# A decoder layer's feed-forward: transposing quantised int8 rows as 16-bit pairs

**Trace summary.** The page is one execution under the profiler, slowest core; times in us unless marked ns, Lnnn a source line. Parts: engine busy times, 40 slices in busy tenths (PEclk is TensorE's granted clock), DMA queues, the critical chain, the costliest instruction groups (busy, mean ns, idle before and its releaser), DMA issues. The chain is left out here.

```text
span 1460.3 us, 30018 instructions
## 1 busy us (share of the span) xinstructions
PE 1394.7 (96%) x10322; PEld 1113.3 (76%) x10322; DVE 977.3 (67%) x1953; ACT 810.1 (55%) x2099; POOL 500.5 (34%) x802
## 2 busy tenths in 40 slices
PE   6899999999999998879999999999996999999998
PEld 5788888888888886469999999999984455555553
DVE  5455565655666554358677767776764889889895
ACT  3566666666666666344444344434431666666665
POOL 5677777777777775200000100010000111111110
PEclk9899999999999999979999999999998999999998
DMA  7666766666666667177755665566425311221111
GB/s 217 160 146 166 182 163 162 167 167 167 167 167 167 163 168 213 43 212 204 232 176 184 219 198 168 181 222 200 155 95 177 112 65 65 73 78 65 65 65 44
DMA packets 110376, 220.43 MB, mean 151 GB/s; under 512 B 12832, under 2 KB 44048, under 8 KB 110320
## 3 DMA queue, kind: packets, MB, share of 16 engines
q1 hardware_dynamic: 110320, 219.70, 52.7%
HBM read 132.61 MB, written 28.31 MB: 110 GB/s over the span
## 5 line engine op out<-in xcount | busy, mean ns | idle before, releaser
L374 ACT ACTIVATE sa_probs<-sa_scores,sa_neg_max 112x224 f32<-112x224 f32 x256 | 119.0, 465 | 122.2 <-DVE sa_neg_max L499 122.2
L289 POOL TENSOR_TENSOR sa_probs<-sa_probs,sa_rsums 112x896 f32<-112x896 f32 x64 | 107.7, 1683 | 109.2 <-DVE sa_rsums L504 109.2
L42 POOL TENSOR_TENSOR rs_tmp<-mean_var,newton 112x2 f32<-112x2 f32 x32 | 6.3, 198 | 389.9 <-DVE mean_var L1217 384.6
L508 DVE COPY sa_probs_t<-sa_turned 112x336 f32<-112x336 f32 x128 | 64.2, 502 | 109.7 <-PE sa_turned L691 109.7
L1618 ACT ACTIVATE ff_gate<-ff_gate_psum,ff_scale_gate 128x512 f32<-128x512 f32 x112 | 74.3, 688 | 102.4 <-PE ff_gate_psum L1815 94.9
L1815 PE MATMUL ff_gate_psum<-ff_gate_w,ff_y_t 128*128 128x512 bf16 x448 | 116.4, 383 | 5.6 <-DMA ff_up_w<-w_ternary 5.5
L1821 PE MATMUL ff_up_psum<-ff_up_w,ff_y_t 128*128 128x512 bf16 x448 | 115.9, 381 | 0.0
L42 POOL TENSOR_TENSOR tile_tmp<-tile_mean_var,tile_newton 128x1 f32<-128x1 f32 x28 | 5.4, 191 | 320.2 <-DVE tile_mean_var L1662 261.6
L1343 PE MATMUL ca_bank<-ca_pt_hi,ca_ctx_hi 125*128 125x224 f32 x384 | 106.3, 277 | 1.5 <-DVE ca_pt_lo L1262 1.5
L691 PE MATMUL sa_turned<-identity,sa_probs 112*112 112x112 f32 x768 | 97.8, 264 | 9.8 <-ACT sa_probs_t L383 7.0
L1840 PE MATMUL ff_down_psum<-ff_down_w,ff_h_t 128*128 128x512 bf16 x448 | 104.1, 386 | 1.5 <-ACT ff_h_t L1627 1.5
(11 more groups left out here) (184 smaller groups left out, 4378.5 us busy)
## 6 DMA issues: line engine op xcount, KB each, us to landing
sa_stacked<-sa_parts SPq DMA_DIRECT2D x512, 112.0 KB, 2.3
ca_ctx_t_raw<-in_context_t SPq DMA_DIRECT2D x32, 750.0 KB, 7.9
ca_ctx_raw<-in_context SPq DMA_DIRECT2D x32, 750.0 KB
sa_w_raw<-in_w_pieces SPq DMA_DIRECT2D x16, 768.0 KB, 5.2
ca_w_piece<-in_w_pieces SPq DMA_DIRECT2D x16, 768.0 KB, 5.0
x_in<-in_x SPq DMA_DIRECT2D x16, 448.0 KB, 4.2
sa_x_res<-in_x SPq DMA_DIRECT2D x16, 448.0 KB, 4.8
x<-sa_x_out SPq DMA_DIRECT2D x16, 448.0 KB, 5.7
```

What stands on the lines that cost most here:

```text
L289: nc.gpsimd.tensor_tensor(probs[gp][:, :, 0:2 * T], probs[gp][:, :, 0:2 * T], late, ALU.mult)
L374: nc.scalar.activation(probs[gp][:, h, 0:2 * T], scores[0:T, h, 0:2 * T], ACT.Exp, bias=neg_max[gp][:, G + h:G + h + 1], accum_out=sums[gp ...
L508: nc.vector.tensor_copy(probs_t[gp][:, h, :], turned[1][0:T, 0:3 * T]).then_inc(turned_dve, 1)
```

**Starting point.**

| | before |
|---|---|
| time, median of 3 | 1461.22 us (1461.02 to 1464.41) |
| profiled execution | 1462.07 us, span 1460.3 us |
| TensorE (PE) busy over the span | 1394.7 us, 96% |
| VectorE (DVE) busy | 977.3 us, 67% |
| ScalarE (ACT) busy | 810.1 us, 55% |
| GpSimd (POOL) busy | 500.5 us, 34% |
| 1150 to 1400 us (feed-forward): PE / DVE / ACT busy | 250.0 / 224.1 / 168.2 us of 250 |
| granted TensorE clock in that stretch | 1.00 |

**Reference program.**

```python
def _act_quant(x):
    scale = 127.0 / jnp.clip(jnp.max(jnp.abs(x), axis=-1, keepdims=True), 1e-05)
    return jnp.clip(jnp.round(x * scale), -128.0, 127.0) / scale
...
def _bitlinear(x, w):
    return jnp.einsum('bsi,oi->bso', _act_quant(x), _weight_quant(w))   # _weight_quant: -1, 0, 1 times a scale
gate = jax.nn.silu(_bitlinear(x, w_gate))      # 512 -> 2048
up = _bitlinear(x, w_up)                       # 512 -> 2048
return _bitlinear(gate * up, w_down)           # 2048 -> 512
...
x = x + _L0_ffn_ref(_layernorm(x, axis=-1), L0_ffn_w_gate, L0_ffn_w_up, L0_ffn_w_down)
```

**Patch.** The quantised rows are kept as int8. Two neighbours in a row are seen as one 16-bit element, so that one transpose turns 256 columns: 2 transposes for y and 8 for h, in place of 4 and 16. A partition of PSUM then holds the pairs (2k, 2k+1) of each row; the copy out of PSUM reads the even and the odd bytes apart and widens them to bf16. Chunk 2c+r of y_t or h_t thus holds features 256c + 2k + r on partition k, and the rows of the three weights are put in that order on the host.

```diff
-        y_q = sb("y_q", [P, D], BF16)
+        y_q = sb("y_q", [P, D], I8)
-        h_q = sb("h_q", [P, F], BF16)
+        h_q = sb("h_q", [P, F], I8)
...
+            def unpacked(pairs, chunks):
+                return pairs.bitcast(I8).rearrange("p (c n r) -> p c r n", c=chunks, r=2)
...
             def turn_y(i, p):
                 act.wait_ge(y_turned, i + 1)
-                nc.scalar.copy(y_t[p][:], yt_psum[:, 0:D].rearrange("p (c n) -> p c n", c=KC)).then_inc(y_t_ready, 1)
+                nc.scalar.copy(y_t[p][:].rearrange("p (c r) n -> p c r n", r=2), unpacked(yt_psum[:, 0:D // 2], KC // 2)
+                               ).then_inc(y_t_ready, 1)
             def turn_h(i, n):
                 act.wait_ge(h_turned, 2 * i + n + 1)
-                nc.scalar.copy(h_t[:, 8 * n:8 * n + 8, :], ht_psum[n][:].rearrange("p (c n) -> p c n", c=8)
-                               ).then_inc(h_t_ready, 1)
+                nc.scalar.copy(h_t[:, 8 * n:8 * n + 8, :].rearrange("p (c r) n -> p c r n", r=2),
+                               unpacked(ht_psum[n][:, 0:512], 4)).then_inc(h_t_ready, 1)
...
-                for c in range(KC):
-                    last = nc.tensor.transpose(yt_psum[:, c * P:(c + 1) * P], y_q[:, c * 128:(c + 1) * 128],
+                pairs = y_q[:].bitcast(BF16)
+                for c in range(KC // 2):
+                    last = nc.tensor.transpose(yt_psum[:, c * P:(c + 1) * P], pairs[:, c * 128:(c + 1) * 128],
                                                identity_bf[:])
...
-                for c in range(8):
-                    k = 8 * n + c
-                    last = nc.tensor.transpose(ht_psum[n][:, c * P:(c + 1) * P], h_q[:, k * 128:(k + 1) * 128],
+                pairs = h_q[:].bitcast(BF16)
+                for c in range(4):
+                    k = 4 * n + c
+                    last = nc.tensor.transpose(ht_psum[n][:, c * P:(c + 1) * P], pairs[:, k * 128:(k + 1) * 128],
                                                identity_bf[:])
...
+    def paired_rows(w):
+        return w.reshape(-1, 128, 2, w.shape[1]).transpose(0, 2, 1, 3).reshape(w.shape)
-    gate, up = (given["L0_ffn_" + name].T.reshape(KC, 128, NC, 512).transpose(0, 2, 1, 3).reshape(FC * 128, 512)
-                for name in ("w_gate", "w_up"))
-    w_pieces = np.concatenate([gate, up, given["L0_ffn_w_down"].T], axis=1)
+    gate, up = (paired_rows(given["L0_ffn_" + name].T).reshape(KC, 128, NC, 512).transpose(0, 2, 1, 3)
+                .reshape(FC * 128, 512) for name in ("w_gate", "w_up"))
+    w_pieces = np.concatenate([gate, up, paired_rows(given["L0_ffn_w_down"].T)], axis=1)
```

More of the change, by code:

```diff
@@ L8 @@
 BF16 = mybir.dt.bfloat16
+I8 = mybir.dt.int8
 ALU = mybir.AluOpType
```

**Outcome.** The kernel needs nearly the same time, 0.43% less.

| | before | after |
|---|---|---|
| time, median of 5 | 1461.22 us (1461.02 to 1464.41) | 1455.94 us (1453.33 to 1457.89) |
| ratio to before, 95% interval | | 0.9957 (0.9945 to 0.9969) |
| span of the profiled execution | 1460.3 us | 1456.1 us |
| TensorE busy, 1150 to 1400 us | 250.0 us | 246.1 us |
| transposes per tile | 20 | 10 |

By the ratio the change makes the kernel 0.43% faster (0.31 to 0.55%, or 4.5 to 8.0 us); the two medians lie 5.3 us apart, which is 0.36%. Ten transposes of 56 ns fewer in each of 28 tiles would have been 15.6 us.

A forecast was written before the change was run, and what follows sets the result against it. TensorE has hardly a gap at 11.48 us a tile, with a loop through ScalarE at the same pace. 1.4 to 2.8 us over the tiles plus half a microsecond: about 2.2 us less, 1459 us, 8 in 10 between 1452 and 1467.

The forecast's parts named there:

- The price of a transpose: TensorE in the feed-forward: 56 ns each, so 10 fewer take 0.56 us off a tile, 15.6 us over 28 tiles.
- A second loop runs at the same pace, and the rest turns into waits for h_t: ScalarE's work, down product, next gate bank: no transpose in it, so the rest of the 0.56 us becomes waiting.
- What is left is 0.05 to 0.1 us a tile: Gain per feed-forward tile after the waits for h_t, 1.4 to 2.8 us in all.
- Half a microsecond more at the last tile: At the last tile nothing overlaps, so half a microsecond more is gained there.
- within 0.3%: Whole kernel: the time changes by no more than 0.3% either way, chance 0.60.
- VectorE and the PSUM copy keep their rates: With int8, h_q stays at 694 ns on VectorE and the copies out of PSUM at 0.96 us each.
- way to a slower kernel: Half-rate h_q or PSUM copies 0.15 us dearer add 0.3 us a tile: 1470 us; slower by over 0.3%, chance 0.18.

**Why the gain was forecast on the right side and too small.**

**The main cause.** The change took 0.56 us of transposes off TensorE in each tile, and a tile got only 0.13 us shorter (11.48 to 11.35 us), because another loop runs nearly as long: ScalarE's silu, rounding of y, two roundings of h, two silus and two copies of h_t, then the down product and one gate bank. It holds no transpose. Four idle transposes added to each tile show it: they cost the kernel before 0.22 us a tile (1464.8 us in all) and the changed kernel nothing (1456.4 against 1455.9 us), where TensorE's idle time before the down product fell from 12.1 to 7.2 us over 22 tiles. The other side of the proof took two changes together. With 0.43 us less rounding for ScalarE the changed kernel's tile fell only to 11.25 us, since a second loop, through the load of the rows two tiles ahead, came up; that load moved earlier did nothing alone (11.35 us), and with both the tile fell to 11.13 us. Moving the rounding of y into ScalarE's idle time, which leaves no work out, gave the same two tiles: 11.25 us alone and 11.13 us with the earlier load. The kernel before stayed at 11.48 us with the shorter rounding and with the moved one, held by its own transposes and matmuls. These are tile times; the medians with the earlier load, 1451.4 and 1452.5 us, lie 3.4 to 4.5 us below the changed kernel's, in intervals that overlap with its own.

**The price of a transpose: right.** 56 ns each had been read from the chain. Four more cost 0.22 us where TensorE sets the pace, 56 ns each. The Trainium skill, TensorE: Matmul & The Clock Gate, "Wait — 56ns, not 53.3ns?", has 55 to 56 ns between matmuls of 128 columns at full clock, and the trace agrees.

**"A second loop runs at the same pace, and the rest turns into waits for h_t": right.** From the first silu to the down product's first weight load is 6.73 us in both kernels, and the idle time ahead of that load went from 0.18 to 0.55 us. Of the 0.56 us, TensorE now spends 0.25 us in a pause before the down product and 0.18 us in waiting for the second half of h_q ahead of its transposes; 0.13 us are left, and that is what a tile gained.

**"What is left is 0.05 to 0.1 us a tile": too small, the term that failed.** The tile got 0.13 us shorter. The size had been put down without a row that gives it, and could have been read before the change:

```profile
1246.76 1.03 PE L1821 MATMUL ff_up_psum<-ff_up_w,ff_y_t 128*128 128x512 bf16 x4
...
1247.62 3.19 PE L1840 MATMUL ff_down_psum<-ff_down_w,ff_h_t 128*128 128x512 bf16 x14
...
1450.45 0.14 PEld L1840 LDWEIGHTS ff_down_psum<-ff_down_w,ff_h_t 128*128 128x128 bf16 x2 [1.65 <-issue]
1450.48 6.41 PE L1840 MATMUL ff_down_psum<-ff_down_w,ff_h_t 128*128 128x512 bf16 x16 [1.51 <-ACT ff_h_t L1627]
```

There the weight load for the down product started at 1247.47 us and its matmul at 1247.62, 0.15 us later, because TensorE was still busy with the up product (1246.76 and 0.86 us). At the kernel's last tile, where TensorE was idle and waited for h_t, the load was at 1450.45 and the matmul at 1450.48, 0.03 us later. The difference, 0.12 us, is how much earlier that matmul could have begun, and it comes within 0.01 us of what the tile gained. It wasn't chance in one tile: between 1150 and 1400 us the matmul followed its load by 0.15 or 0.16 us in the kernel before, and by 0.03 us in every tile of the changed one. Over 27 tiles 0.13 us are 3.5 us, where the forecast had 1.4 to 2.8.

**"Half a microsecond more at the last tile": half of it.** From the down product of the last tile but one to that of the last, 7.88 us (1442.60 to 1450.48) became 7.66 us (1439.81 to 1447.47). The two halves of h_q end 0.6 us apart, so the second half's transposes wait for VectorE, and ScalarE copies the first half meanwhile.

**The sum.** 2.2 us had been forecast and 1459 us; measured were 5.3 us in the medians and 1455.94 us, inside the range of 1452 to 1467. That range is no strong test, as the 1461.22 us of the kernel before lie in it too. The forecast's terms, 1.4 to 2.8 and 0.5 us, add up to 1.9 to 3.3 us, and 2.2 lies in the lower half of that. The likeliest case had been "within 0.3%", and the measured 0.43% (0.31 to 0.55%) is beyond it: that case missed, narrowly. What the runs explain is 3.5 + 0.2 = 3.7 us. In the two profiles, 4.2 us apart, another 1.2 us lies in the last down product (6.41 us before, 5.23 after), which ran partly at half clock in both, while the changed kernel's feed-forward began 0.7 us later (third normalisation at 1137.1 us, against 1136.4). The 1.2 us can't be put down to the change: the same product took 3.61 us in two other runs with 20 transposes, and 3.61 to 6.38 us in runs with 10. The remaining 1.6 us of the medians lie within what single runs differ by (1453.3 to 1457.9 us) and stay open.

**"VectorE and the PSUM copy keep their rates": right.** The subtraction that writes h_q took 694 ns with bf16 and with int8, the copy of 1024 elements out of PSUM 1014 ns from bf16 and 1016 ns from packed int8. The forecast's way to a slower kernel, 8-bit forms at half rate, didn't come about. Its 1470 us were too high as well: 0.3 us more for the copies would have made ScalarE's loop 11.35 + 0.3 = 11.65 us, which is 0.17 us above the 11.48 us of before, so about 1466 us (an estimate from these tile times).

**What to carry to other kernels.**

An engine that is busy 100% of a stage need not be the only thing that sets its pace: follow the loop from tile to tile through the other engines before pricing work taken from the busiest one. The slack of the second loop is in the profile before the change, as the gap between a weight load and its matmul beyond the one seen where the engine is idle. When a loop is shortened and the gain doesn't come, look for the wait that has appeared: here three loops lay within 0.25 us of one another (11.48, 11.35 and about 11.25 us), so that each fix alone gave at most 0.13 us, and the fix for the third gave nothing until the second was made.

**What the runs showed of the hardware.**

The transposes carried the pairs of int8 of this input, each pair as one bf16 element, through TensorE and PSUM, and the changed kernel still gave the layer's result; pairs that this input doesn't hold were not tried. ScalarE reads single bytes two apart from PSUM as fast as whole 16-bit elements (1016 against 1014 ns for 1024).

The same last down product of 16 matmuls took 3.61 to 6.41 us in eleven profiles. It comes after a stretch in which TensorE mostly waits for the last tile to be rounded and copied. In the kernel before, the granted clock over it was (stretch, then busy time of each engine with counts, granted clock, DMA share and GB/s):

```profile
1444.00:1448.00 4.00, 2.46 (x16) 1.03 (x14) 2.73 (x8) 2.37 (x2) 0.00 (x0) 1.00 0.01 3
1448.00:1452.00 4.00, 2.49 (x19) 1.23 (x17) 0.30 (x1) 1.93 (x2) 0.00 (x0) 0.67 0.16 62
1452.00:1456.00 4.00, 4.00 (x11) 1.34 (x10) 0.00 (x0) 0.00 (x0) 0.00 (x0) 0.50 0.00 0
```

and in the same kernel with the y rounding first:

```profile
1444.00:1448.00 4.00, 2.46 (x16) 1.06 (x14) 2.73 (x8) 2.37 (x2) 0.00 (x0) 1.00 0.01 4
1448.00:1452.00 4.00, 2.49 (x23) 1.37 (x21) 0.27 (x1) 1.93 (x2) 0.00 (x0) 1.00 0.16 62
1452.00:1456.00 4.00, 2.02 (x9) 0.75 (x8) 0.75 (x1) 0.00 (x0) 0.00 (x0) 1.00 0.04 16
```

With TensorE busy for 2.46 us between 1444 and 1448 us in both, one execution ran it at 0.50 of full clock (1.2 GHz) for most of its length and the other at 1.00 (2.4 GHz). Why the clock was granted differently is open. That alone is up to 2.8 us of difference between two profiles, more than half of the gain under study, and a reason to take the tile's time from the middle of the run.
